# Attention chunks: last values pulled ahead of the row sums, merge first, and the row sums inverted between two block transposes

### What does this kernel compute?

```python
q, k = l2norm_axis1(q), l2norm_axis1(k)
sim = jnp.einsum('bihd,bjhd->bhij', q, k) * SCALE
attn = jax.nn.softmax(sim, axis=-1)
out = jnp.einsum('bhij,bjhd->bhid', attn, v)
...
out = jnp.einsum('bxyd,dc->bxyc', out, w_out) + b_out
```

### What was edited?

At a boundary the last two value tiles of the old chunk are issued together after the scores of tile 3, so that the row sums come after the scores of tile 4 instead of tile 5, and the values of the new chunk are evenly spaced afterwards. VectorE merges before its first addition of the chunk. ScalarE no longer copies the sums: VectorE transposes them out of PSUM in 32 x 32 blocks into SMC, inverts one column out of 32 (16 per partition) into SMR, and transposes a broadcast of SMR back into REC. GpSimd normalises after it has issued the fourth pair of DMAs of a chunk, before it waits for them, instead of before it issues them. The end of a batch entry uses the same transposes.

```diff
+SUMMED = LAG - 1
...
-    if jt < LAG:
-        return [jt - LAG]
-    return [] if jt == LAG else [0] if jt == LAG + 1 else [1, 2] if jt == LAG + 2 else [jt - LAG]
+    if jt == SUMMED - 1:
+        return [-2, -1]
+    return [] if jt == SUMMED else [jt - LAG]
...
                         nc.gpsimd.dma_start(DACC[:, PART[p]], EA[:, k % 2, PART[p]], accum_op=ALU.add).then_inc(s_dacc[p], 16)
+                    if k == 4 and c:
+                        normalise(c - 1)
                     freed(c, k)
...
-                            if k == 4 and c:
-                                normalise(c - 1)
                             accumulate(c, k)
...
-                        if s == 2 * LAG and c:
+                        if s == 2 * SUMMED and c:
                             copy_out(b * NCH + c)
-                        if s == 2 * LAG + 2 and c:
-                            act.wait_ge(s_sum, b * NCH + c)
-                            nc.scalar.activation(SMC[:, :], PV, ACT.Copy).then_inc(s_smc, 1)
...
-                def reciprocals(after, ready, row_sums):
-                    dve.wait_ge(ready, after)
+                def sums_turned(after, row_sums):
+                    dve.wait_ge(s_sum, after)
+                    dve.wait_ge(s_smr, after - 1)
+                    v.transpose(SMC[:, :], row_sums).then_inc(s_smc, 1)
+                def reciprocals(after):
+                    dve.wait_ge(s_smc, after)
+                    dve.wait_ge(s_rec, after)
+                    v.reciprocal(SMR[:, :].unsqueeze(2), SMC[:, :].rearrange("p (g d) -> p g d", d=D)[:, :, 0:1]).then_inc(s_smr, 1)
+                    dve.wait_ge(s_smr, after)
                     dve.wait_ge(s_ot, after)
-                    v.reciprocal(REC[:, :], row_sums).then_inc(s_rec, 1)
+                    v.transpose(REC[:, :].rearrange("p (g d) -> p g d", d=D),
+                                SMR[:, :].unsqueeze(2).to_broadcast([P, CH // D, D])).then_inc(s_rec, 1)
...
+                    before(lambda: merge(chunk, 1 - par, safe))
                     for p in range(2):
                         dve.wait_ge(s_exp, chunk * STEPS + 2 * 2 + p + 1)
                         v.tensor_tensor(ACC[:, par, PART[p]], exps(0, p), exps(2, p), ALU.add).then_inc(s_adds, 1)
-                    before(lambda: merge(chunk, 1 - par, safe))
...
+                    before(lambda: sums_turned(chunk, PV))
...
                         if jt == NORMALISED:
-                            before(lambda: reciprocals(chunk, s_smc, SMC[:, :]))
+                            before(lambda: reciprocals(chunk))
...
-                dve.sem_inc(s_smc, 1)
-                reciprocals(b * NCH + NCH, s_sum, SM)
+                sums_turned(b * NCH + NCH, SM)
+                reciprocals(b * NCH + NCH)
...
-                        if c and jt == LAG:
+                        if c and jt == SUMMED:
                             pe.wait_ge(s_pvc, b * NCH + c + 1)
                             sums(b * NCH + c, (c + 1) % 2)
```

More of the change, by code:

```diff
@@ L204, in hybrid_kernel @@
         SMC = sb("SMC", [P, CH])
+        SMR = sb("SMR", [P, CH // D])
         Z2 = sb("Z2", [P, 2, 2 * C])
@@ L264, in hybrid_kernel @@
         s_smc = sem("s_smc")
+        s_smr = sem("s_smr")
         s_pvc = sem("s_pvc")
```

### Where does the old version spend its time?

One profiled execution on the slowest core, in us unless ns is written; L12 is line 12 of the kernel. 1 busy time (PEld: TensorE's weight loads), 2 busy tenths in 40 slices (PEclk: granted clock), 3 DMA queues, 4 the chain that ended last, 5 costly groups with the idle time before them and its releaser, 6 DMA issues.

```text
span 2965.8 us, 68521 instructions
## 1 busy us (share of the span) xinstructions
PE 2827.3 (95%) x28462; PEld 890.1 (30%) x28462; DVE 2525.6 (85%) x3555; ACT 2405.4 (81%) x3137; POOL 704.7 (24%) x726
## 2 busy tenths in 40 slices
PE   6999999998899999999889999999988999999998
PEld 3111111174411111128431111112843111111383
DVE  5888999877888899987788898888778888888877
ACT  4999999953799999985479999997548999999744
POOL 1122222113412222211432212211152212212115
PEclk9999999998999999999899999999999999999999
DMA  2656555600265665550026555555002556656400
GB/s 84 120 107 115 108 112 111 114 16 15 61 121 107 114 115 109 109 113 2 22 72 115 111 112 113 108 110 101 1 22 58 112 111 115 115 101 115 87 1 29
DMA packets 72142, 258.05 MB, mean 87 GB/s; under 512 B 8160, under 2 KB 10240, under 8 KB 71808
## 3 DMA queue, kind: packets, MB, share of 16 engines
q0 software_dynamic: 64512, 234.91, 42.0%
q1 hardware_dynamic: 7296, 18.51, 1.7%
HBM read 10.12 MB, written 8.39 MB: 6 GB/s over the span
## 4 chain that ended last, share of the span: by engine, by line
ACT 41%; PE 37%; issue 8%; DVE 6%; DMA 5%; ACTq 1%; POOL 1%; SPq 0%; POOLq 0%; DVEq 0%
PE BK L1116 35%; ACT KE L565 29%; ACT EA L565 10%; DMA RM<-EA 5%; PE BK L1121 2%; DVE XT L889 1%; ACTq L564 1%; DVE ST L679 1%; ACT KE L582 1%; ACT K L619 1%; DVE X L927 0%; POOL RM L449 0%; DVE X L1094 0%; DVE GST L720 0%; DVE RU L673 0%
## 5 line engine op out<-in xcount | busy, mean ns | idle before, releaser
L889 DVE TENSOR_TENSOR XT<-XT,KE 128x512 f32<-128x512 f32 x1344 | 1575.2, 1229 | 121.7 <-ACT KE L565 119.2
L565 ACT ACTIVATE KE<-BK 128x512 f32<-128x512 f32 (+1 forms) x1536 | 1488.3, 1021 | 114.4 <-PE BK L1116 44.2
L1116 PE MATMUL BK<-Q,K 32*64 32x512 f32 x16384 | 1142.1, 613 | 18.2 <-ACT KE L565 12.0
L1116 PE MATMUL BK<-KE,V 128*32 128x512 f32 x6144 | 815.4, 604 | 4.6 <-ACT SMC L554 4.5
L449 POOL DMA_DIRECT2D RM<-EA x448 | 393.2, 965 | 1498.3 <-ACT KE L565 563.2
L565 ACT ACTIVATE EA<-BK 128x512 f32<-128x512 f32 (+1 forms) x512 | 496.9, 1025 | 22.9 <-PE BK L1116 1.1
L1116 PEld LDWEIGHTS BK<-Q,K 32*64 32x64 f32 x16384 | 238.7, 130 | 876.9 <-ACT KE L565 627.2
L1116 PEld LDWEIGHTS BK<-KE,V 128*32 128x32 f32 x6144 | 125.4, 108 | 621.3 <-issue 570.0
L1116 PE MATMUL BK<-EA,V 128*32 128x512 f32 x2048 | 272.7, 604 | 0.0
L647 ACT ACTIVATE RM<-BK,GT 128x128 f32<-128x128 f32 x512 | 145.1, 371 | 128.5 <-PE BK L1116 116.0
L1116 PE MATMUL BK<-WEXP,XT 128*128 128x512 f32 x512 | 239.6, 616 | 9.3 <-DVE X L1094 9.3
(11 more groups left out here) (187 smaller groups left out, 1719.1 us busy)
## 6 DMA issues: line engine op xcount, KB each, us to landing
RM<-EA POOLq DMA_DIRECT2D x224, 768.0 KB, 7.0
RM<-EA POOLq DMA_DIRECT2D x224, 256.0 KB, 3.3
XN<-in_x SPq DMA_DIRECT2D x16, 512.0 KB, 5.8
out<-X SPq DMA_DIRECT2D x16, 512.0 KB, 2.6
WEXP<-in_L_ffn_expert_w SPq DMA_DIRECT2D x1, 512.0 KB, 6.8
CONST<-in_consts SPq DMA_DIRECT2D x1, 384.0 KB, 5.6
WQKV<-in_L_conv_w_qkv SPq DMA_DIRECT2D x1, 192.0 KB, 2.3
WQKV<-in_L_attn_W_qkv SPq DMA_DIRECT2D x1, 192.0 KB, 5.9
```

What stands on the lines that cost most here:

```text
L565: nc.scalar.activation(exps(jt, p), scored(c * T + jt, p).rearrange("p a n -> p (a n)"), ACT.Exp, scale=SCALE0).then_inc(s_exp, 1)
L889: v.tensor_tensor(acc, acc, exps(jt, p), ALU.add).then_inc(s_adds, 1)
L1116: return nc.tensor.matmul(o, lhsT, rhs, start=start, stop=stop, skip_group_check=shared)
```

### How fast was the old version?

| what | figure |
|---|---|
| time, median of 3 runs | 2967.32 us |
| profiled execution, its own time / span | 2967.85 / 2965.8 us |
| TensorE (PE) busy | 2827.3 us, 95% |
| VectorE (DVE) busy | 2525.6 us, 85% |
| ScalarE (ACT) busy | 2405.4 us, 81% |
| GpSimd (POOL) busy | 704.7 us, 24% |
| chain that ended last | ACT 41%, PE 37%, issue 8%, DVE 6%, DMA 5% |
| first batch, starts of the reciprocals L843 | 7 in a row, 141.6 to 546.7 us |
| 340 to 407 us (one chunk): PE / DVE / ACT busy of 67.00 us | 66.26 / 60.82 / 62.81 us |
| accumulating DMA of three heads, issue to landing (median) | 7.0 us |

### What happened to the run time?

The kernel needs nearly the same time, 0.49% more.

The changed kernel takes 2979.91 us (median of 20 runs, 2970.73 to 2993.28) against 2965.57 us for the kernel before (median of 20 runs). The ratio is 1.0049, with a 95% interval of 1.0039 to 1.0059: slower by about 14 us, where 2948 us had been forecast.

The account below looks back on a forecast made before the run. The prediction took TensorE to bound the attention. Savings of 0.5 us at each of 28 boundaries (14 us) and 1.3 us at each batch entry's end (5 us) gave 2948 us, between 2928 and 2970 us.

Parts of the forecast that it names:

- TensorE paces the attention: Inside the attention, scores and values of a tile follow each other without a gap, 2.04 us per tile.
- at most 1.2 us can go from each of the 28 chunk boundaries: Chunk boundaries: tiles and sums make 66.3 us of 67.5 us, leaving at most about 1.2 us each, 34 us in all.
- The copy of the old chunk's output out of PSUM (PV) hides under the scores: At a boundary, TensorE's 0.53 us wait for ScalarE's copy of PV vanishes, as the copy runs during tile 4's scores.
- a transpose takes about 0.7 us: VectorE's transpose before the new chunk's first values takes 0.7 us, under one 1.0 us tile of scores, costing nearly nothing.
- a little late at some boundaries: VectorE, merging early, would be slightly late for some chunk boundaries; saving reckoned at 0.5 us each, 14 us in all.
- The shorter inversion at a batch entry's end: The inversion ahead of the last projection shortens, saving 1.3 us at each batch entry's end, 5 us in all.
- The way to a slower kernel that the prediction named: Early merge waits for DMAs; TensorE waits 1.5 us instead of 0.74 us at 28 boundaries: 2988 us; slower had chance 0.14.

### Why was the prediction wrong?

The prediction said faster, 2948 us; measured were 2979.91 us against 2965.57 us, 0.49% slower.

- **TensorE paces the attention, and at most 1.2 us can go from each of the 28 chunk boundaries: right where no DMA holds it up.** When the wait for the last DMA pair was taken out of the changed kernel, TensorE had no gap left at a boundary, and the kernel took 2934.22 us, 28 us less than the kernel before with the same cut (2962.34 us). The forecast had put the most that could go at 34 us.
- **The copy of the old chunk's output out of PSUM (PV) hides under the scores, and a transpose takes about 0.7 us: right.** TensorE's wait for that copy (14.1 us before) is gone, and the transpose took 0.70 us.
- **VectorE comes "a little late at some boundaries", so that 0.5 us is saved at each: this is the step that failed.** VectorE waited for the DMAs ahead of the merge at all 28, 137.6 us in total against 10.3 us before. The prediction had seen that the last pair of accumulating DMAs lands at about the time of the old merge, and trusted that without GpSimd's normalising it would land early enough at most boundaries. It did not follow the other end: the next chunk's first DMA starts only when VectorE has set up DACC, the tile that the DMAs add to, anew, and the change puts the two first additions (2.35 us) and the transpose (0.70 us) between the landing and that. What the normalising gave (53.31 to 51.70 us from first to last DMA pair of a chunk) was more than taken back there (13.76 to 15.86 us from the last pair to the next first one). The balance, 0.4 to 0.6 us in each of 28 chunks by how the steps are counted, is 10 to 17 us, of the size of the 14.3 us lost; TensorE's attention took 10.0 us longer.
- **The shorter inversion at a batch entry's end gives 1.3 us, 5 us in all: wrong, nothing came.** The inversion did get shorter (3.35 us before; at the first batch entry's end now 1.74 us, from 617.11 to 618.85 us, for two transposes and a small reciprocal). But TensorE's last projection stands in its order behind other matmuls, and VectorE waited 1.36 us for it instead. From TensorE's last row sums to VectorE's layer norm behind the projection it is 16.5 us before and after, as the mean of the four ends.
- **The way to a slower kernel that the prediction named, the early merge waiting for the DMAs, is how it began; its price went by another path.** It had been priced at 21 us over the kernel before, with TensorE waiting 1.5 us for the transpose at each boundary. TensorE waited 11.8 us for it in all, and nearly twice as long (21.6 us) for the row sums, which need the merge; and the DMAs' next round, which the price left out, started late. That 14 us came, near the 21 us, is in part luck.

**The main cause is the merge ahead of VectorE's first additions, which makes all that follows wait for the last DMA pair.** With that pair taken out, the changed kernel took 2934.22 us, 46 us less and 1.1% faster than the kernel before, which itself gained only 3 us by the same cut. Put into the kernel before by itself, the early merge made it 4.3% slower (3089.07 us), with VectorE waiting 195.0 us for the DMAs; 47 us of that stand in the step from the landing to the next DMA pair, and 66 us in the run of DMA pairs, where GpSimd's normalising of the old chunk, 145.8 us instead of 62.8 us, stood ahead of the fourth pair. An engine that works in order, stopped at a wait, holds up all that stands behind it: additions that did not need the DMAs, the transpose that TensorE needs, the new DACC that the next DMAs need.

The other parts decide how much of it shows. With ScalarE's copy and the long reciprocal put back in place of the transposes, the changed kernel took 2967.96 us, as long as the kernel before, though VectorE still waited 132.8 us ahead of the merge. So 12 of the 14 us come only with the transposes behind the wait; without the wait they cost TensorE nothing. The normalising moved behind the DMA issue is worth 28 us in the changed kernel (3007.99 us with it put back). TensorE's new order made no difference in the changed kernel (2979.26 us with the old one).

Left open: the changed kernel with only the merge put back behind the first additions was not run, so how the 14 us divide between the early merge and the transposes behind it is not shown. How the time between a chunk's DMA pairs divides between the DMAs themselves and the exponentials that they wait for was not separated either.

### What carries over to other kernels?

Before a wait is moved to the front of an in-order engine's work, look at what stands behind it that doesn't need it, and at who needs that. Follow buffers that are filled again in every round as a loop, from the landing to the next start: what is put between the two lengthens every round once this loop is the longest, even on an engine with 15% of idle time. A measure off the path (here the normalising) can be worth a lot once another change has put its neighbours on the path, so parts of a bundle need to be judged with and without each other.

### What did the runs show of the hardware?

GpSimd's multiplication of two 128x512 tiles took as little as 1.27 us, where it began beside a gap of VectorE or where VectorE added from PSUM (the ends of the batch entries). With the early merge put alone into the kernel before, where VectorE ran additions of two SBUF tiles back to back, it took up to 9.50 us. One of 8.93 us started at 920.38 us, in the middle of VectorE's 22.73 us of additions, and ended at 929.31 us, 1.1 us after their end at 928.18 us. The Trainium skill, "SBUF — State Buffer", section "SBUF: two separate sides", says that VectorE and GpSimd contend for a shared pair of ports by an exclusive lock, also when a VectorE operation has two SBUF inputs and GpSimd reads SBUF; the trace agrees in this one, as the 8.93 us end with VectorE's gap and not in proportion to its load. Not every long one ends so: the one of 9.50 us, from 2111.12 us, ended with no gap of VectorE in the trace (25 additions in a row from 2096.16 to 2125.11 us).

In the changed kernel TensorE idled for 3.24 us ahead of the row sums at one chunk boundary (up to 407.65 us), and its granted clock fell to half within this time. Windows of the changed kernel (stretch, its length, busy us and instructions of PE, PEld, DVE, ACT and POOL, then the granted clock, the DMA share and GB/s):

```profile
398.00:404.00 6.00, 6.00 (x76) 1.27 (x72) 0.00 (x0) 5.80 (x7) 0.00 (x0) 1.00 0.84 161
407.70:413.20 5.50, 5.50 (x32) 0.68 (x32) 5.50 (x6) 1.59 (x2) 0.00 (x0) 0.50 0.00 0
414.40:420.00 5.60, 5.60 (x80) 1.14 (x72) 4.74 (x6) 5.28 (x6) 0.77 (x1) 1.00 0.99 187
```

A granted clock of 0.50 is the lower of the two levels, 1.2 GHz. The sums took 1.93 us instead of the 1.07 us that they take at full clock, the scores 2.01 us instead of 1.11 us and the values 1.94 us instead of 1.07 us, so that a wait of 3.24 us cost 2.6 us more (0.86 + 0.90 + 0.87). The trace has such a stretch at three of the 28 boundaries, after 2.8 to 3.2 us of idle time; that of the kernel before has it at two, after 2.1 to 2.2 us.
